# A graph layer with a mixture of experts on one core: gathers four rounds ahead, empty expert tiles between certain ones, LayerNorm ahead of the edge steps

## The edit

- LEAD: gathers are issued four rounds ahead instead of two.
- Order of a chunk's tiles: possibly empty ones are spread between the certain ones, instead of standing together; `LAST` certain tiles end the chunk (6 or fewer, and 1 for the last two chunks).
- Four rounds (chunk 0) or one (chunks 1 and 2) stand between a chunk's places and its first expert tile.
- Prologue: the edge lists are loaded by ScalarE's queue; VectorE does the edge steps 1 to 4 after all blocks are normalised; TensorE turns two pairs of tiles, then sums the first three blocks' Gram matrix at one go; ScalarE copies the even pairs and VectorE the odd ones.
- Tail: z of the last chunk stands behind the first tile left over from chunk 2, its route is spread over the following ones, its table comes after 5 tiles of chunk 3; fetches and additions are laid out anew.

```diff
-LEAD = 2
+LEAD = 4
-LAST_TILES = 6
-IDS = [list(range(low - LAST_TILES)) + list(range(low, m)) + list(range(low - LAST_TILES, low)) for low, m in zip(MIN_TILES, MT)]
+LAST = [min(6, low * 5 // 8) if c < NCH - 2 else 1 for c, low in enumerate(MIN_TILES)]
+def tile_order(c):
+    low, n = MIN_TILES[c] - LAST[c], MT[c] - MIN_TILES[c]
+    ids = []
+    for i in range(low):
+        ids += [i] + list(range(MIN_TILES[c] + n * i // low, MIN_TILES[c] + n * (i + 1) // low))
+    return ids + list(range(low, MIN_TILES[c]))
+IDS = [tile_order(c) for c in range(NCH)]
...
+        def all_turned(eng):
+            eng.wait_ge(xnT_even, (len(PAIRS) + 1) // 2)
+            eng.wait_ge(xnT_odd, len(PAIRS) // 2)
...
             EARLY += phase(c, fill, left)
             if c + 2 < NCH:
+                for _ in range(4 if c == 0 else 1):
+                    EARLY.append(fill.pop(0))
                 EARLY += with_weights(c, left) + [("head", c)]
                 left = [("tile", n) for n in range(T0[c], T0[c + 1])]
-                now, turns = len(left) - LAST_TILES, len(fill)
+                now, turns = len(left) - LAST[c], len(fill)
...
-        sure = len(tiles) - LAST_TILES
-        TAIL = [z, y, unit] + with_weights(NCH - 2, over) + [("head", NCH - 2)] + tiles[:2] + [logits] + tiles[2:4] + [ranks] + tiles[4:sure + 1]
-        TAIL += [table] + places(NCH - 1) + with_weights(NCH - 1, tiles[sure + 1:]) + [("head", NCH - 1)]
+        kept = with_weights(NCH - 2, over) + [("head", NCH - 2)]
+        at = [n for n, item in enumerate(kept) if item[0] == "tile"]
+        TAIL = kept[:at[0] + 1] + [z] + kept[at[0] + 1:at[1] + 1] + [y, unit] + kept[at[1] + 1:]
+        TAIL += tiles[:2] + [logits] + tiles[2:4] + [ranks, tiles[4], table] + places(NCH - 1)
+        TAIL += with_weights(NCH - 1, tiles[5:]) + [("head", NCH - 1)]
+        at, fetched, added, weighed = 0, 0, 0, False
+        for item in list(TAIL) + [("tile", n) for n in range(T0[NCH - 1], T0[NCH])]:
+            at += 1
+            if at > len(TAIL):
+                TAIL.append(item)
+            weighed = weighed or item == table
+            if item[0] in ("z", "route") or item[0] == "tile" and item[1] >= T0[NCH - 2]:
+                last = FIRST[NCH - 1] if item[0] == "tile" and item[1] > T0[NCH - 1] else FIRST[NCH - 2]
+                for _ in range(2):
+                    if weighed and added < fetched - (2 if fetched < last else 0):
+                        TAIL.insert(at, ("back", added))
+                        at, added = at + 1, added + 1
+                    if fetched < last and fetched < added + FR:
+                        TAIL.insert(at, ("fetch", fetched))
+                        at, fetched = at + 1, fetched + 1
...
         @block.sync
             for c in range(NB):
...
-                if c == 0:
-                    sp.wait_ge(edge_pad, 1)
-                    for a, v in ((edge_ints[:, 0, :], src), (edge_ints[:, 1, :], dst), (edge_rows[:, 2, :], edge_weight)):
...
         @block.scalar
+            act.wait_ge(edge_pad, 1)
+            for a, v in ((edge_ints[:, 1, :], dst), (edge_ints[:, 0, :], src), (edge_rows[:, 2, :], edge_weight)):
...
-                if c == 1:
-                    act.wait_ge(dve_done, EPS_STEP)
-                for _ in range(2 if c > 1 else 0):
-                    evac_pair(pairs.pop(0))
-            for n in pairs:
-                evac_pair(n)
+            act.wait_ge(dve_done, EPS_STEP)
+            for n in range(0, len(PAIRS), 2):
+                even_pair(n)
...
         @block.vector
-            for c in range(NB):
+            statistics(0)
+            for c in range(1, NB):
                 statistics(c)
-                if c > 0:
-                    normalise(c - 1)
-                    edges(c - 1)
+                normalise(c - 1)
+                if c == 1:
+                    edges(0)
             normalise(NB - 1)
-            edges(4)
+            for n in range(1, len(PAIRS), 2):
+                if n // 2 < 4:
+                    edges(n // 2 + 1)
+                odd_pair(n)
...
         @block.tensor
+            turn_pair(0)
+            turn_pair(1)
+            edges(0)
+            for b in range(EARLY_GRAM):
+                normed(b)
+                gram_tiles(TILE0[b], TILE0[b + 1])
+            edges(1)
+            for n in range(2, len(PAIRS)):
+                turn_pair(n)
+                if n in (3, 5):
+                    edges(n // 2 + 1)
```

More of the change, by code:

```diff
@@ L59, with even_runs @@
 MIN_TILES = [-(-2 * n * TP // P) for n in COUNTED]
-IDS = [list(range(low - LAST_TILES)) + list(range(low, m)) + list(range(low - LAST_TILES, low)) for low, m in zip(MIN_TILES, MT)]
+LAST = [min(6, low * 5 // 8) if c < NCH - 2 else 1 for c, low in enumerate(MIN_TILES)]
[5 more added lines that the diff above has]
+    return ids + list(range(low, MIN_TILES[c]))
+def even_runs(ids):
+    runs, at = [], 0
+    while at < len(ids):
+        n = 1
+        while at + n < len(ids) and ids[at + n][0] - ids[at + n - 1][0] == ids[at + min(1, n)][0] - ids[at][0]:
+            n += 1
+        runs.append(ids[at:at + n])
+        at += n
+    return runs
+IDS = [tile_order(c) for c in range(NCH)]
 MTT = T0[NCH]
@@ L229, in build @@
         xnT_psum = sem("xnT_psum")
-        xnT_ready = sem("xnT_ready")
+        xnT_even = sem("xnT_even")
+        xnT_odd = sem("xnT_odd")
         gram_psum = sem("gram_psum")
@@ L294, in build, with turned_pair @@
         SPLIT = ((0, 112), (112, TP))
+        def turned_pair(n):
+            nt = PAIRS[n][1]
+            return bank[n % 2][:, 0:KC * nt * TP].rearrange("p (c j n) -> p c j n", c=KC, j=nt)
+        def all_turned(eng):
+            eng.wait_ge(xnT_even, (len(PAIRS) + 1) // 2)
+            eng.wait_ge(xnT_odd, len(PAIRS) // 2)
         def msg_at(i):
@@ L457, in build @@
         tiles = [("tile", n) for n in range(T0[NCH - 2], T0[NCH - 1])]
-        sure = len(tiles) - LAST_TILES
-        TAIL = [z, y, unit] + with_weights(NCH - 2, over) + [("head", NCH - 2)] + tiles[:2] + [logits] + tiles[2:4] + [ranks] + tiles[4:sure + 1]
-        TAIL += [table] + places(NCH - 1) + with_weights(NCH - 1, tiles[sure + 1:]) + [("head", NCH - 1)]
-        at, fetched = 0, 0
-        for item in list(TAIL):
-            at += 1
[L464 to L477, removed]
+        kept = with_weights(NCH - 2, over) + [("head", NCH - 2)]
+        at = [n for n, item in enumerate(kept) if item[0] == "tile"]
@@ L631, in _ @@
             for c in range(NCH):
[L632 to L637, removed]
+                for sure in (True, False):
+                    for part in even_runs([(T0[c] + at, i) for at, i in enumerate(IDS[c]) if (i < MIN_TILES[c]) == sure]):
+                        step = part[1][0] - part[0][0] if len(part) > 1 else 1
+                        pool.iota(iotaM[:, part[0][0]:part[-1][0] + 1:step], [[1, len(part)]], base=part[0][1], channel_multiplier=0,
+                                  allow_small_or_imprecise_dtypes=True)
             const(pool.memset(backi[:], 0))
@@ L734, in _, with even_pair @@
             act.dma_start(eps1[:], gnn_eps.rearrange("(a n) -> a n", a=1).broadcast_to([P, 1])).then_inc(eps_in, 16)
-            def evac_pair(n):
+            act.wait_ge(edge_pad, 1)
+            for a, v in ((edge_ints[:, 1, :], dst), (edge_ints[:, 0, :], src), (edge_rows[:, 2, :], edge_weight)):
+                flat_v = v.rearrange("a n -> (a n)")
+                for g0, g1 in ((0, WHOLE_G), (WHOLE_G, FULL_G)):
+                    act.dma_start(a[g0:g1, :], flat_v[g0 * GE:g1 * GE].rearrange("(g e) -> g e", e=GE)).then_inc(edges_in, 16)
+                act.dma_start(a[FULL_G:FULL_G + 1, 0:LAST_E],
+                              flat_v[FULL_G * GE:EDGES].rearrange("(g e) -> g e", g=1)).then_inc(edges_in, 16)
+            def even_pair(n):
                 t0, nt = PAIRS[n]
                 act.wait_ge(xnT_psum, n + 1)
[L740 to L745, removed]
+                act.activation(column_pair(xnT, t0, nt), turned_pair(n), ACT.Copy)
+                act.activation(column_pair(aggT, t0, nt), turned_pair(n), ACT.Identity, scale=eps1[:, 0:1]).then_inc(xnT_even, 1)
             for c in range(NB + 1):
@@ L937, in edges, with odd_pair @@
                     dve.tensor_copy(flagi[:, 1:2], flagf[:, 3 + 2 * R:4 + 2 * R]).then_inc(late_ready, 1)
-            for c in range(NB):
+            def odd_pair(n):
+                t0, nt = PAIRS[n]
+                dve.wait_ge(xnT_psum, n + 1)
+                dve.tensor_copy(column_pair(xnT, t0, nt), turned_pair(n))
+                dve.tensor_scalar(column_pair(aggT, t0, nt), turned_pair(n), eps1[:, 0:1], None, ALU.mult).then_inc(xnT_odd, 1)
+            statistics(0)
+            for c in range(1, NB):
                 statistics(c)
-                if c > 0:
-                    normalise(c - 1)
-                    edges(c - 1)
+                normalise(c - 1)
+                if c == 1:
+                    edges(0)
```

(27 more changed lines are left out.)

## The program it belongs to

```python
xn = _layernorm(x)
# graph part
msgs = edge_weight[:, None] * xn[src]
agg = segment_sum(msgs, dst, num_segments=N)
h = relu(((1.0 + eps[0]) * xn + agg) @ w1 + b1)
gnn = h @ w2 + b2
# mixing part: q, k, v in 8 heads; p = k^T v / N; (q p) @ Wfc.T + bfc
x = x + gnn + mix(xn)
# expert part, on u = layernorm(x)
u = layernorm(x);  un = layernorm(u) * gamma + beta
top_vals, top_idx = top_k(un @ Wr + br, 2);  w = softmax(top_vals)
y = sum over the two experts e of w_e * (gelu(un @ W1[e] + b1[e]) @ W2[e] + b2[e])
out = x + y
```

## Where the time went without the edit

| | before |
|---|---|
| median of 3 runs | 844.17 us (839.78 to 847.16) |
| profiled execution, its own time | 847.54 us |
| span of the profile | 845.8 us |
| TensorE busy | 599.4 us (71%) |
| GpSimd busy | 505.2 us (60%) |
| VectorE busy | 355.8 us (42%) |
| ScalarE busy | 191.4 us (23%) |
| granted TensorE clock, mean | 0.842 |
| chain that ended last | GpSimd 40%, TensorE 28%, issue 17%, DMA 5%, VectorE 5% |

### Profiler output for the unedited kernel

One profiled execution on the slowest core, in us unless ns is written; L12 is line 12 of the kernel. 1 busy time (PEld: TensorE's weight loads), 2 busy tenths in 40 slices (PEclk: granted clock), 3 DMA queues, 4 the chain that ended last, 5 costly groups with the idle time before them and its releaser, 6 DMA issues.

```text
span 845.8 us, 13055 instructions
## 1 busy us (share of the span) xinstructions
PE 599.4 (71%) x3391; PEld 465.5 (55%) x3391; DVE 355.8 (42%) x1309; ACT 191.4 (23%) x512; POOL 505.2 (60%) x549
## 2 busy tenths in 40 slices
PE   1846677844765069979882997986969677878691
PEld 1734346722452048856671785765846456867580
DVE  5435336522256024453660334563355422343752
ACT  1660110000120013232310223311234132242220
POOL 2057777777777777777777774437776277331202
PEclk9978687966877569999797899989889879979796
DMA  8389838333333378775444996526775068566772
GB/s 212 103 262 393 300 107 301 105 105 107 106 106 105 88 255 266 239 232 177 136 120 126 326 296 211 154 57 183 248 267 158 26 183 252 159 175 196 207 208 86
DMA packets 96013, 155.32 MB, mean 184 GB/s; under 512 B 18509, under 2 KB 60163, under 8 KB 95798
## 3 DMA queue, kind: packets, MB, share of 16 engines
q1 hardware_dynamic: 54774, 75.56, 27.6%
q0 software_dynamic: 28768, 67.57, 27.2%
q10 hardware_dynamic: 12384, 11.15, 3.9%
HBM read 119.09 MB, written 35.08 MB: 182 GB/s over the span
## 4 chain that ended last, share of the span: by engine, by line
POOL 40%; PE 28%; issue 17%; DMA 5%; DVE 5%; ACT 2%; SPq 1%; DVEq 1%; PEldq 1%; POOLq 0%; ACTq 0%; PEld 0%
POOL ring L680 20%; POOL xnT L680 14%; PE bank L1436 11%; PE bank L1448 8%; POOL place_rows L707 5%; PE bank L1304 2%; DMA shared<-in_W 2%; PE bank L1344 1%; PE bank L1212 1%; PE bank L1424 1%; DVE xfTe L1141 1%; DMA place_rows<-shared,backi 1%; DMA xres<-in_x 1%; PE bank L1352 1%; DMA y_rows<-ye 1%
## 5 line engine op out<-in xcount | busy, mean ns | idle before, releaser
L680 POOL DMA_INDIRECT ring<-xn_rows,srct x224 | 212.2, 947 | 128.9 <-issue 67.7
L680 POOL DMA_INDIRECT xnT<-xn_rows,srct x192 | 181.9, 947 | 58.6 <-issue 58.6
L1436 PE MATMUL bank<-xfTe,shared 128*128 128x128 f32 x1104 | 154.8, 300 | 17.8 <-DVE xfTe L1141 12.6
L1436 PEld LDWEIGHTS bank<-xfTe,shared 128*128 128x128 f32 x1104 | 149.5, 214 | 24.7 <-DVE xfTe L1141 16.3
L954 DVE TENSOR_SCALAR onehot<-iotaP,rel,wt 128x64 f32<-128x64 f32 x416 | 99.3, 335 | 139.6 <-PE bank L1304 139.4
L1448 PE MATMUL bank<-w2e,hT 128*128 x552 | 133.2, 384 | 17.1 <-DVE ye L1150 7.8
L846 ACT ACTIVATE hT<-bank,b1T 128x128 f32<-128x128 f32 x340 | 97.2, 368 | 205.1 <-PE bank L1436 180.4
L1448 PEld LDWEIGHTS bank<-w2e,hT 128*128 128x128 f32 x552 | 100.1, 191 | 32.7 <-issue 21.5
L1141 DVE TENSOR_SCALAR xfTe<-bank,gammaT,betaT 128x128 f32<-128x128 f32 x170 | 61.8, 404 | 120.7 <-PE bank L1424 120.1
L1304 PE MATMUL bank<-ring,onehot 128*64 128x256 f32 x448 | 72.4, 479 | 43.6 <-DMA ring<-xn_rows,srct 41.4
L707 POOL DMA_INDIRECT place_rows<-shared,backi x50 | 59.2, 1183 | 70.5 <-DVE backi L1121 56.1
(11 more groups left out here) (167 smaller groups left out, 535.4 us busy)
## 6 DMA issues: line engine op xcount, KB each, us to landing
shared<-in_W SPq DMA_DIRECT2D x69, 512.0 KB, 5.1
ue<-place_rows SPq DMA_DIRECT2D x85, 128.0 KB, 3.8
y_rows<-ye ACTq DMA_DIRECT2D x85, 128.0 KB, 3.8
place_rows<-zeros SPq DMA_DIRECT2D x2, 2688.0 KB, 20.7
w2e<-in_W SPq DMA_DIRECT2D x1, 4096.0 KB, 16.6
place_rows<-zeros SPq DMA_DIRECT2D x2, 1920.0 KB, 22.7
ring<-xn_rows,srct POOLq DMA_INDIRECT x224
xnT<-xn_rows,srct POOLq DMA_INDIRECT x192
```

Source lines behind the costliest of these rows:

```text
L680: pool.indirect_dma_start(out=msg_at(r * RT + j), out_offset=None, in_=xn_rows, in_offset=bass.IndirectOffsetOnAxis(ap=at(j), axis=0)).the ...
L1436: ins = pe.matmul(bank[1 + k % 2][:, m * P:(m + 1) * P], w1s[:, k % S4, c, m * P:(m + 1) * P], xfTe[:, k % 2, c, :], start=(c == 0), stop= ...
```

## Expected

The prediction took GpSimd to bound the kernel up to about 500 us, then TensorE and GpSimd in turns with waits between. It summed 844 - 9 (start) - 10 (lead) - 7 (tail) = 818 us, range 798 to 838.

## On the chip

Run time went up by 2.1%.

The kernel after takes 863.16 us (860.08 to 868.17, 4 runs) where the kernel before, on the same chip, takes 845.66 us (839.78 to 848.85, 4 runs): a ratio of 1.0213, 95% interval 1.0157 to 1.0268. It is slower by 2.1%, about 18 us.

What follows compares the result with a forecast made beforehand.

Steps and rivals of the forecast that it cites:

- its rival: At chunk 0's places, no wait before them: lead delays them 20 us less the start's 9, adding 11: 855 us; slower 0.05.
- the lead's term: Before later places, where GpSimd already waits for positions (10.97 and 19.99 us): gathers four rounds ahead fill the wait, gain 10 us.
- Prologue: counted 9 us: At the start: edge steps and loads leave the chain, first gather near 38 instead of 47.25 us, gain 9 us to the end.
- Tail: counted 7 us: In the tail: earlier positions and sums, and empty tiles between real ones, remove short gaps; 7 of 15.8 us waits gained.
- in small part: At TensorE's 34.0 us wait for the first placed rows: rounds fill it only in small part; no gain counted.

## Afterwards

### Why the prediction was wrong

The forecast was 818 us, 27 below the kernel before; the time is 863.16 us, 18 above. It had named the mechanism that decided it, but as its rival.

**The main cause is the lead of four rounds, put in front of places in a queue that was already full.** GpSimd issues the gathers and the places in one order. Its list held four rounds of gathers ahead of TensorE's round instead of two, and so the places of chunks 0, 1 and 2 stand 16 gathers of 1.25 us, 20 us, further back. With this one constant changed in the kernel before, the time went from 845.18 to 877.63 us (ratio 1.0402); in the kernel after without the extra rounds, taking it back gave 831.39 us instead of 864.21 (ratios 0.9857 and 1.0240). By the ratios that is 34 and 32 us, twice the same answer. The positions of chunk 0 were written at 269.2 us with either lead, and the first place went from 277.75 to 298.28 us; TensorE stood 52.3 us for the first placed rows instead of 34.0.

The Trainium skill, page "GPSIMD Engine Reference", section "Key points", gives GpSimd as the only engine for indirect and gather DMAs. By that rule places can't go round the gathers on another engine; the trace agrees in that gathers, places and fetches (L705, L732 and L748 of the kernel after) all stand on GpSimd.

**The step that failed** is the lead's term in the sum: "the gathers fill the wait; I count 10 us of gain". Where 10 us of gain were counted, the lead cost 32 to 34. A wait of 10.97 us stood before chunk 2's places and one of 19.99 before chunk 3's. But in front of chunks 0 and 1 GpSimd waited for nothing: their positions were written 8.6 and 4.8 us before it came to them (269.19 and 277.75; 433.89 and 438.71), and there every gather moved ahead is a delay at full price. The first place of chunk 0 came 14.8 us later than before in the kernel after, that of chunk 1 20.1 us. The 10.97 us wait was indeed filled, it is 0.30 after, but with 20 us of gathers, which stood behind longer waits for a slot, a free buffer for gathered rows (48.2 us for slots in the whole span instead of 19.2). At chunk 3 there was nothing to fill the wait with: in both kernels all 416 gathers stand in front of that chunk's places, the last of them ending at 651.06 us before and 658.09 after. The wait grew to 40.57, because TensorE, with its tiles late, reached the chunk's products late (first graph product at 663.21 us instead of 634.34).

**The rival was right and too small.** The prediction said that the places of chunk 0, having no wait before them, would come later by 20 us less the start's gain, and gave 855 us and a chance of 0.05. It assumed a delay of 11 us at chunk 0 that stays 11 us. The delay was 14.8 us there and 26.9 at chunk 2. With the lead of four alone in the kernel before, it grew from 20.5 to 33.2 us, and in between GpSimd stood 43.0 us for slots where the kernel before stood 30.1 for slots and positions together: with five slots and a lead of four, GpSimd is soon held by a TensorE that is itself late. In that kernel TensorE had 17.8 us less work from 270 to 440 us (105.48 busy instead of 123.23) and 17.0 us more from 672 to 850 us (139.71 instead of 122.70), where GpSimd has no gathers left to run beside it.

**Prologue: counted 9 us, worth about 7 by the trace; it was not run alone.** The first gather did come 12.1 us earlier, better than forecast, since VectorE's edge step no longer stands before the last block (normalised at 28.73 us instead of 43.46). But VectorE now also copies the odd pairs, and the first one-hots came at 56.12 us instead of 52.17, so that, with gathers ready earlier, GpSimd waited 6.57 us for a slot at 61.94 us, a wait that isn't there before. With only prologue and tail changed, the first gather came 13.2 us early, 6.53 us were lost again in such a wait, and the first place of chunk 0 was at 270.54 us, 7.2 us early, and chunk 3's 6.5 us early.

**Tail: counted 7 us for earlier positions and for the empty tiles, worth about 10, and by another part than thought.** With prologue and tail alone the last chunk's places stood 28 us earlier (724.60 instead of 752.97), yet the stretch from chunk 3's first place to the end was 177.1 us, 2.4 more than before: the last chunk's tiles wait for TensorE and not for their places. Putting empty tiles between used ones made that stretch 164.7 us, and the time fell from 842.18 to 831.39 us. With the old tile order the stretch across the three empty tiles cost TensorE 15.9 and 9.6 us in the last two chunks, alternating 11.1 and 7.7. The two used tiles behind each run cost another 6.5 us in all: TensorE did the first at a granted clock of 0.50, and 16 of its matmuls took 3.78 and 3.75 us instead of 1.95.

**The extra rounds before the tiles** were not given a term; the prediction only said that they fill TensorE's 34.0 us wait for the first placed rows "in small part". At a lead of four they do nothing that can be measured (864.21 us without, 863.16 with). At a lead of two they cost 10 us (842.45 against 831.39), because two of the four are gathered only behind the places and TensorE stood 28.53 us for one of them.

The parts in a row, each a step in the ratio to the kernel before times 845 us: prologue and tail -2.6 (interval -5.1 to -0.3), alternation -9.5, lead of four +32.4, extra rounds -2.3 (inside the intervals): +18.0 us. The prediction's terms for start and tail, 16 us together, measured 12; the lead's, -10, measured +32. Another order of the steps gives other parts: the alternation is worth some 6 us at a lead of four, and the extra rounds cost 10 us at a lead of two.

What stays open: why TensorE takes longer across a run of three empty tiles than across the same tiles spread; the traces show the gaps and the slower tiles behind them, no run isolated either. A lead of three, and more slots beside the lead of four, were not tried, so how much of the 32 us a larger ring would take back is not known.

### What to carry to other kernels

Before work is prefetched deeper on an engine that issues in order, look at what stands behind it in the same queue: if that engine has no wait in front of the later item, each instruction moved ahead delays it by its full length. A wait in one stage (here 10.97 and 19.99 us late in the kernel) is no permission to move work in all stages. Measure the parts of a bundle one by one: here one part cost 32 us and hid 12 us that the others had won.

### What the runs showed of the hardware

GpSimd's pace of gathers was the same in heavy and in light traffic. It was 15.13 us busy for 20 us of the span, one gather per 1.25 us, both from 72 to 92 us, at 393 GB/s, and from 400 to 420 us, at 139 GB/s, in the kernel before.

The price of TensorE's waits did not end with them. In the kernel after, 16 matmuls of a round took 3.68 us right after a wait of 9.40 us, and the 16 of the next round took 1.95 us, some 11 us later:

```profile
328.22 3.68 PE L1355 MATMUL bank<-xnT,onehot 128*64 128x256 f32 x16 [9.40 <-DMA xnT<-xn_rows,srct]
...
343.39 1.95 PE L1355 MATMUL bank<-xnT,onehot 128*64 128x256 f32 x16
```

The granted clock was 0.50 of full speed from 328 to 332 us, and 1.00 from 340 to 350. The slower tiles behind a run of empty ones are the same thing: 0.50 from 741 to 746 us, 1.00 from 752 to 763, in the kernel with prologue and tail alone.
